# Dynamic convolution: mixed weights stationary with 512 pixels moving, taps in five products, gates of all images ahead of the loop

## The diff under test

The gates of all 16 images are computed ahead of the loop: 128 products for the channel means, one product that spreads and sums the shares, one sigmoid. The shift of the batch norm is computed there too, for all images at once, with the output channels on the partitions.

In the loop the mixed weights are the stationary operand (128 x 64) and 512 pixels of the image move. The two halves of an image go to the output partitions 0 to 63 and 64 to 127, which are two column tiles of the array. A fourth copy of the image, one row higher, stands beside the third, so that two taps of the last column share a product, and five products replace six. ScalarE applies scale, shift and relu in one instruction. The result has channels on the partitions and is transposed back by four transposes, and VectorE adds it to the state. The loop takes two images a turn with two buffers each, and the transposes and the copies of the next pair are put among the convolutions of this one. Counters of earlier stages are used again.

The function before is shown above in full, so runs of removed lines and most empty lines are left out here.

```diff
+        kernel_w = k.sbuf(ctx, f"{name}_kernel_w", [P, kernels, products, C])
+        att_w = k.sbuf(ctx, f"{name}_att_w", [C, 1, kernels])
+        columns = k.sbuf(ctx, f"{name}_columns", [P, kernels + 4])
+        gates = k.sbuf(ctx, f"{name}_gates", [P, B, kernels])
+        shares = k.sbuf(ctx, f"{name}_shares", [C, B, kernels])
+        inv = k.sbuf(ctx, f"{name}_inv", [P, 1])
+        shift = k.sbuf(ctx, f"{name}_shift", [P, B])
+        stage = k.sbuf(ctx, f"{name}_stage", [P, 2, TILES, 2, C])
+        image = k.sbuf(ctx, f"{name}_image", [P, 2, 2, padded, W])
+        mix_w = k.sbuf(ctx, f"{name}_mix_w", [P, 2, products, C])
+        result = k.sbuf(ctx, f"{name}_result", [P, 2, HALF])
+        image_ps = k.psum(ctx, f"{name}_image_ps", [P, 2, N])
+        conv_ps = k.psum(ctx, f"{name}_conv_ps", [P, 2, HALF])
+        back_ps = k.psum(ctx, f"{name}_back_ps", [P, 2, HALF])
+        biases = columns[:, 0:kernels]
+        gamma, beta, run_mean, run_var = (columns[:, kernels + n:kernels + n + 1] for n in range(4))
+        load_constants(k, [(kernel_w[:], w["L3_conv_weight"]), (att_w[:, 0, :], w["L3_conv_att_w"]),
+                           (columns[:], w["L3_conv_columns"])])
+        pooled, shares_ready, gates_ready = (k.counter(f"{name}_{n}") for n in ("pooled", "shares_ready", "gates_ready"))
+        deviation = k.counter(f"{name}_deviation")
+        prepared = k.counter(f"{name}_prepared", 0)
...
+            @block.tensor
+            def _(pe):
+                for b in range(B):
+                    for j in range(TILES):
+                        last = nc.tensor.matmul(conv_ps[0:C, 0, b:b + 1], k.normed[:, b * TILES + j, :],
+                                                c["ones"][:, 0:1], start=(j == 0), stop=(j == TILES - 1))
+                last.then_inc(pooled.sem, 1)
+                pe.wait_ge(*shares_ready.at(1))
+                nc.tensor.matmul(back_ps[:, 0, 0:B * kernels], c["ones"][0:C, :],
+                                 shares[:].rearrange("c b k -> c (b k)"), start=True, stop=True).then_inc(gates_ready.sem, 1)
+            @block.scalar
+            def _(act):
+                act.wait_ge(*prepared.at(1))
+                nc.scalar.activation(run_var, run_var, ACT.Sqrt).then_inc(deviation.sem, 1)
+                act.wait_ge(*gates_ready.at(1))
+                nc.scalar.activation(gates[:].rearrange("p b k -> p (b k)"), back_ps[:, 0, 0:B * kernels],
+                                     ACT.Sigmoid, scale=1.0 / N).then_inc(gates_ready.sem, 1)
             @block.vector
             def _(dve):
                 step = Chain(prepared, dve)
                 v = nc.vector
                 v.memset(image[:], 0.0)
...
+                step.then(v.tensor_scalar(run_var, run_var, 1e-5, None, ALU.add))
+                dve.wait_ge(*deviation.at(1))
+                step.then(v.reciprocal(inv[:], run_var))
+                step.then(v.tensor_tensor(inv[:], inv[:], gamma, ALU.mult))
+                dve.wait_ge(*pooled.at(1))
+                v.tensor_tensor(shares[:], over(conv_ps[0:C, 0, 0:B], kernels), att_w[:].to_broadcast([C, B, kernels]),
+                                ALU.mult).then_inc(shares_ready.sem, 1)
+                dve.wait_ge(*gates_ready.at(2))
+                step.then(v.tensor_scalar(shift[:], gates[:, :, 0], biases[:, 0:1], None, ALU.mult))
+                for n in range(1, kernels):
+                    step.then(v.scalar_tensor_tensor(shift[:], gates[:, :, n], biases[:, n:n + 1], shift[:],
+                                                     ALU.mult, ALU.add))
+                step.then(v.tensor_scalar(shift[:], shift[:], run_mean, inv[:, 0:1], ALU.subtract, ALU.mult))
+                step.then(v.tensor_scalar(shift[:], shift[:], beta, None, ALU.add))
...
         @block.gpsimd
         def _(gp):
             staged.open_with(gp)
...
+            with gp.Fori(0, pairs) as pair:
+                for which in range(2):
+                    gp.wait_ge(*turned.before(pair, which + 1))
+                    for copy in range(2):
+                        last = nc.gpsimd.tensor_copy(stage[:, which, :, copy, :], k.normed[:, batch(2 * pair + which), :])
+                    last.then_inc(staged.sem, 1)
         @block.tensor
         def _(pe):
...
+            def turn(pair, which):
+                pe.wait_ge(*staged.now(pair, which + 1))
+                pe.wait_ge(*image_ready.before(pair, 4 * which + 4))
+                k.settle(pe)
                 for j in range(TILES):
...
+                    last = nc.tensor.transpose(image_ps[:, which, j * P:j * P + P],
+                                               stage[:, which, j].rearrange("p a c -> p (a c)"), c["ident"][:])
+                last.then_inc(turned.sem, 1)
+            def convolve(pair, which):
+                pe.wait_ge(*image_ready.now(pair, 4 * which + 4))
+                pe.wait_ge(*weights_ready.now(pair, which + 1))
+                pe.wait_ge(*result_ready.before(pair, which + 1))
+                for n in range(products):
+                    slot, y = (0, n) if n < side else (1, 2 * (n - side))
+                    for half in range(2):
+                        top = y + half * H // 2
                         last = nc.tensor.matmul(
...
+                            conv_ps[half * C:half * C + C, which, :], mix_w[:, which, n, :],
+                            image[:, which, slot, top:top + H // 2, :].rearrange("c h w -> c (h w)"),
+                            start=(n == 0), stop=(n == products - 1))
                 last.then_inc(conv_done.sem, 1)
+            def give_back(pair, which):
+                pe.wait_ge(*result_ready.now(pair, which + 1))
+                pe.wait_ge(*added.before(pair, which + 1))
+                k.settle(pe)
+                for j in range(TILES // 2):
+                    last = nc.tensor.transpose(back_ps[:, which, j * P:j * P + P],
+                                               result[:, which, j * P:j * P + P], c["ident"][:])
+                last.then_inc(returned.sem, 1)
+            def both(pair, more):
+                convolve(pair, 0)
+                if more:
+                    turn(pair + 1, 0)
+                convolve(pair, 1)
+                give_back(pair, 0)
+                if more:
+                    turn(pair + 1, 1)
+                give_back(pair, 1)
+            for e in (turned, conv_done, returned):
+                e.open_with(pe)
+            turn(0, 0)
+            turn(0, 1)
+            with pe.Fori(0, pairs - 1) as pair:
+                both(pair, True)
+            both(pairs - 1, False)
         @block.scalar
         def _(act):
...
+            def lay(pair, which):
+                act.wait_ge(*turned.now(pair, which + 1))
+                act.wait_ge(*conv_done.before(pair, which + 1))
+                for copy in range(side + 1):
+                    x, higher = min(copy, side - 1), copy // side
+                    rows = slice(copy % 2 * C, copy % 2 * C + C)
                     to, source = shifted(x - side // 2)
-                    nc.scalar.activation(image[rows, x // 2, side // 2:side // 2 + H, to],
-                                         image_ps[rows].rearrange("c (h w) -> c h w", w=W)[:, :, source],
+                    top = side // 2 - higher
+                    nc.scalar.activation(image[rows, which, copy // 2, top:top + H, to],
+                                         image_ps[rows, which, :].rearrange("c (h w) -> c h w", w=W)[:, :, source],
                                          ACT.Copy).then_inc(image_ready.sem, 1)
...
+            def finish(pair, which):
+                act.wait_ge(*conv_done.now(pair, which + 1))
+                act.wait_ge(*returned.before(pair, which + 1))
+                nc.scalar.activation(result[:, which, :], conv_ps[:, which, :], ACT.Relu, scale=inv[:, 0:1],
+                                     bias=shift[:, bass.ds(2 * pair + which, 1)]).then_inc(result_ready.sem, 1)
+            def both(pair, more):
+                for which in range(2):
+                    finish(pair, which)
+                    if more:
+                        lay(pair + 1, which)
+            for e in (image_ready, result_ready):
+                e.open_with(act)
+            lay(0, 0)
+            lay(0, 1)
+            with act.Fori(0, pairs - 1) as pair:
+                both(pair, True)
+            both(pairs - 1, False)
         @block.vector
         def _(dve):
...
+            v = nc.vector
+            def prepare(step, pair, which):
+                dve.wait_ge(*conv_done.before(pair, which + 1))
                 for n in range(kernels):
+                    gate = gates[:, bass.ds(2 * pair + which, 1), n]
                     if n == 0:
-                        mixed = v.tensor_scalar(mix_w[:], kernel_w[:, 0], gate[:, 0:1], None, ALU.mult)
+                        mixed = v.tensor_scalar(mix_w[:, which], kernel_w[:, 0], gate, None, ALU.mult)
                     else:
```

(114 more changed lines are left out.)

14 lines of the change are left out of this document (3 added, 11 removed).

## The program it belongs to

```python
def _L3_conv_ref(x, att_w, weight, bias, gamma, beta, run_mean, run_var):
    pooled = x.mean(axis=(2, 3))
    att = jax.nn.sigmoid(pooled @ att_w.T)
    agg_w = jnp.einsum('bk,koipq->boipq', att, weight)
    agg_b = att @ bias

    def conv_one(xi, wi):
        return lax.conv_general_dilated(xi[None], wi, window_strides=(1, 1), padding=((1, 1), (1, 1)), dimension_numbers=('NCHW', 'OIHW', 'NCHW'))[0]
    out = jax.vmap(conv_one)(x, agg_w) + agg_b[:, :, None, None]
    inv = gamma / jnp.sqrt(run_var + 1e-05)
    out = (out - run_mean[None, :, None, None]) * inv[None, :, None, None] + beta[None, :, None, None]
    return jax.nn.relu(out)
...
x = x + _L3_conv_ref(_ln_c(x), L3_conv_att_w, L3_conv_weight, L3_conv_bias, L3_conv_gamma, L3_conv_beta, L3_conv_run_mean, L3_conv_run_var)
```

## Where the time went without the edit

| what | value |
|---|---|
| median of 3 runs | 21036.72 us (21034.91 to 21149.48) |
| the profiled execution's own time | 21047.15 us |
| its span | 21045.3 us |
| PE, PEld busy over the span | 17006.5 us (81%), 12267.5 us (58%) |
| DVE, ACT, POOL busy over the span | 14265.1 us (68%), 4534.2 us (22%), 6836.6 us (32%) |

### One profiled run, no edit

One profiled execution on the slowest core, in us unless ns is written; L12 is line 12 of the kernel. 1 busy time (PEld: TensorE's weight loads), 2 busy tenths in 40 slices (PEclk: granted clock), 3 DMA queues, 4 the chain that ended last, 5 costly groups with the idle time before them and its releaser, 6 DMA issues. The chain is left out here.

```text
span 21045.3 us, 382676 instructions
## 1 busy us (share of the span) xinstructions
PE 17006.5 (81%) x151985; PEld 12267.5 (58%) x151985; DVE 14265.1 (68%) x26618; ACT 4534.2 (22%) x7052; POOL 6836.6 (32%) x6489
## 2 busy tenths in 40 slices
PE   0777777699789898898988989889898668987585
PEld 0554555433378778787786877868778334443262
DVE  1666666622378878788787887878878388888213
ACT  0555555422210100101001011010110212221212
POOL 0000000000056656566565665656656100000000
PEclk9888888899899999999999999999999689988555
DMA  6000000000022222122221222212212000000000
GB/s 24 2 2 2 2 2 2 3 0 0 12 50 59 50 54 62 47 60 52 53 63 43 61 53 53 63 44 61 55 51 62 15 3 0 0 0 1 6 0 12
DMA packets 617331, 621.50 MB, mean 30 GB/s; under 512 B 412090, under 2 KB 513955, under 8 KB 615019
## 3 DMA queue, kind: packets, MB, share of 16 engines
q0 software_dynamic: 262144, 516.30, 9.2%
q1 hardware_dynamic: 353462, 81.59, 3.3%
HBM read 567.50 MB, written 29.95 MB: 28 GB/s over the span
## 5 line engine op out<-in xcount | busy, mean ns | idle before, releaser
L1805 PE MATMUL def_selected_ps<-def_parts,def_onehot 128*128 128x192 bf16 (+2 forms) x104448 | 7684.9, 238 | 1135.1 <-DVE def_onehot L2012 1067.0
L1805 PEld LDWEIGHTS def_selected_ps<-def_parts,def_onehot 128*128 128x128 bf16 x104448 | 7447.3, 102 | 1451.3 <-DVE def_onehot L2012 1246.6
L2012 DVE TENSOR_SCALAR def_onehot<-def_spread_rows,def_q_of 128x512 bf16<-128x512 f16 x8712 | 2648.1, 374 | 482.6 <-ACT def_spread_rows L1921 335.8
L1921 ACT ACTIVATE def_spread_rows<-def_spread_ps 128x512 f16<-128x512 f32 x1089 | 650.0, 597 | 9237.6 <-PE def_spread_ps L1789 9226.3
L1692 POOL DMA_INDIRECT def_patches<-def2a_table,def_index x1920 | 2058.1, 1072 | 1228.3 <-DVE def_stage L2062 630.2
L1692 POOL DMA_INDIRECT def_patches<-def2b_table,def_index x1920 | 2086.0, 1086 | 1064.4 <-issue 631.7
L1048 PE MATMUL attn_probs_ps<-ident,attn_probs 128*128 128x128 f32 x8192 | 1190.2, 292 | 509.7 <-ACT attn_probs_t L1123 465.7
L2485 DVE SCALAR_TENSOR_TENSOR lin_depthwise<-lin_wide,lin_depth,lin_depthwise 128x1024 f32<-128x1024 f32 x1152 | 1480.3, 1285 | 41.3
L2025 DVE TENSOR_TENSOR def_products<-def_selected_ps,def_share 128x768 f32<-128x768 f32 (+2 forms) x1088 | 870.6, 800 | 885.7 <-PE def_selected_ps L1805 864.0
L1048 PEld LDWEIGHTS attn_probs_ps<-ident,attn_probs 128*128 128x128 f32 x8192 | 948.8, 149 | 882.5 <-ACT attn_probs L1115 771.2
L1191 DVE CUSTOM_DVE_ANT_0 attn_logits<-attn_scores,attn_bias 128x1024 f32<-128x1024 f32 x1024 | 1252.7, 1225 | 225.7 <-PE attn_scores L1037 206.7
(11 more groups left out here) (369 smaller groups left out, 19688.3 us busy)
## 6 DMA issues: line engine op xcount, KB each, us to landing
def_patches<-def2a_table,def_index POOLq DMA_INDIRECT x1920
def_patches<-def2b_table,def_index POOLq DMA_INDIRECT x1920
def_patches<-def1a_table,def_index POOLq DMA_INDIRECT x896
def_patches<-def1b_table,def_index POOLq DMA_INDIRECT x896
attn_bias<-bias_table SPq DMA_DIRECT2D x128, 60.0 KB
def2a_table<-def_stage SPq DMA_DIRECT2D x32, 192.0 KB
def_raw<-def2a_table SPq DMA_DIRECT2D x8, 768.0 KB
def2b_table<-def_stage SPq DMA_DIRECT2D x32, 192.0 KB
```

Of the source, the lines that this page charges most:

```text
L1805: last = nc.tensor.matmul(selected_ps[:, slot, j * s.spacing:j * s.spacing + s.patch], onehot[:, slot, q, j * P:j * P + P], parts[:, v.whi ...
L2012: last = v_.tensor_scalar(onehot[:, slot, q, :], spread_rows[:, slot, :], q_of[:, q:q + 1], None, ALU.is_equal)
```

## A guess before measuring

TensorE's products and weight loads were taken to set the loop's pace. Pooling, gates and first pair, 136 us of images and 5 us drain make 187 us against 668 plus some 5 us, giving 20560 us, range 20495 to 20740 us.

## On the chip

New time over old: 0.9742, so faster.

The changed kernel took 20517.21 us (median of four runs, 20504.42 to 20533.77) for 21035.82 us before (four runs); the ratio is 0.9742, with a 95% interval of 0.9708 to 0.9776. The forecast was 20560 us, between 20495 and 20740 us.

The account below looks back on a forecast made before the run.

Parts of the forecast that it names:

- What ends in the stage comes off the end: Whole launch: stages follow one another, so the dynamic convolution loop's saving shortens the launch, a gain near 480 us.
- The pace of the old convolution: Old loop: TensorE's products and weight loads set the pace, 29.64 of 41.78 us an image, 48 products as 96 passes.
- The clock: New loop: granted clock 0.50 before; long moving operands without gaps may raise it and halve the 18.5 or 9.3 us.
- The column tiles: New convolution: 20 passes cost 18.5 us in a row at low clock, 9.3 us if both tiles run side by side.
- 46 us ahead of the loop: Ahead of the new loop: pooling 30 us, gate chain about 6 us, first pair's transposes and copies 10 us.
- The time of an image, 8 to 9 us: New loop: likeliest time of one image, 16 of them 136 us, with ScalarE and VectorE hidden behind TensorE.
- the case with the high clock and the tiles side by side: New loop: both helping and ScalarE near the limit, an image takes 6.5 us, gain over 510 us.
- the cases without: New loop: with low clock and no overlap an image takes 21.5 us and the gain is 285 us.
- 925 ns: New convolution: pass length taken from the next stage's passes of this size with 64 output columns; 20 passes an image.
- the best case: New loop: high clock and tiles side by side, ScalarE near the limit, 6.5 us an image, gain over 510 us.
- the 673 us assumed: Old stage: sixteen images at 668 us and some 5 us of preparation before them.
- The way to be slower: New loop: column-tiled f32 products take twice the passes serially, all else exposed, 45 us an image, about 21130 us; slower 0.01.

## Review

### Why the prediction was right in direction and low in size

The main cause of the gain, with its numbers: the stage of the dynamic convolution went from 724.5 us to 177.7 us, because an image takes 5.97 us for 41.78 us. By far the most of it, 467 us, came from products that all fill the 128 rows of the array and from work laid so that TensorE has no gaps, together with the full clock that came only where both held. The runs below separate this, all measured by the length of the stage. Each kernel between the first and the last was run once; the launch is that run's, for the first and the last the median of four.

| kernel | stage, us | launch, us | granted clock in the loop |
|---|---|---|---|
| before: work in a row, three of six products with 64 rows | 724.5 | 21035.82 | 0.50 |
| before, all products with 128 rows | 582.1 | 20912.13 | 0.50 |
| changed pipeline, old operands, two of five products with 64 rows | 489.8 | 20874.58 | 0.50, but for the first products |
| changed pipeline, old operands, all products with 128 rows | 257.4 | 20671.96 | 1.00 from the second image |
| the change, its work put in a row again | 289.4 | 20636.86 | between 0.50 and 1.00, 0.85 on average |
| the change, the halves one behind the other | 217.9 | 20522.87 | 1.00 |
| the change | 177.7 | 20517.21 | 1.00 |

The launches differ by other amounts than the stages, because the time outside the stage moved between 20303 and 20413 us from run to run. The two kernels with the old operands in the changed pipeline do not compute the convolution (pixels and channels land exchanged, and the one with 64 rows leaves half of two taps out); they measure the pace alone.

Filling the rows in the kernel before gave 142.5 us. The pipeline alone (gates ahead, two images in flight, five products for six) gave 234.7 us. Both together gave 467.1 us, 89.9 us more than their sum, and only both together, among the kernels that keep the image stationary, held the clock at 2.4 GHz for 1.2 GHz. So 85% of the gain of 546.8 us needs neither the exchange of the operands nor the column tiles. Exchange and column tiles gave at most the last 79.7 us (the kernel without them still transposes its result back, some 10 us in all, which it would not need); 40.2 us of them went away again when the halves were convolved one behind the other, where a few passes of the two tiles still overlapped.

**What ends in the stage comes off the end.** The prediction held that the stages follow one another, so that the loop's saving is the launch's. It was right: behind the stage both kernels need 482 us. That the median of the launch fell so near the forecast is in part luck: outside the stage the profiled run of the changed kernel took 33 us longer than that of the kernel before, which hid a part of the gain. With the stage's 547 us alone the launch would have come to some 20490 us, below the forecast range (an estimate, 21036.72 less 546.79).

**The pace of the old convolution.** The prediction said that TensorE's products and their weight loads set it, in 96 passes of 309 ns. Nearly a third of that was something else. With the same loads of 128 columns, but 128 rows in every product, a pass of the old kernel took 216 ns. What it lost was the change between products of 128 and of 64 rows, some 190 ns each time, which the diff removes by laying a fourth copy of the image. The new convolution was costed from passes of another stage, so this did not enter the sum.

**The clock.** The prediction said that long moving operands without gaps may raise the clock, and priced it as a chance. It did reach 1.00, but 2 us ahead of the first convolution, behind sixteen transposes of 128 columns in a row. In the two kernels of the changed pipeline with the image stationary it rose at the same place. What differed was whether it stayed. With 512 columns moving and no gaps it stayed to the end. With 64 columns moving it fell 1.3 to 1.5 us into the first convolution; with full rows it came back at the second image and stayed, with half rows among them it did not come back in 400 us. With 512 columns moving but gaps of 4.4 to 4.8 and 1.2 us an image it alternated, and a convolution took 6.21 us or more for 4.51 us. So the reason given, long moving operands without gaps, was not the only way to the full clock. Why the products of 64 columns lost it at first and what brought it back is not shown, and each of these kernels was run once. The Trainium skill (TensorE: Matmul & The Clock Gate, Why this matters for your kernels) advises to keep TensorE busy continuously to get the full rate. The runs agree as far as this: with the old operands and full rows the clock was 0.50 where 12 us of gaps and short work stood between the convolutions, and 1.00 where they were closed. They differ in that this was not enough: TensorE was busy for 100 of 100 us, with half-row products among the others, at 0.50, and pooled for 27 us without a gap at 0.50.

**The column tiles.** The prediction took side by side as possible and did not commit. Twenty passes of 512 columns took 4.51 us when neighbours lay in different column tiles and 7.14 us when only those at the seam of the two halves did. The Trainium skill (TensorE: Matmul & The Clock Gate, Part 3: Packing small matmuls — row/col tiling) says that products whose outputs lie in different column groups run concurrently; the trace agrees, also for f32 products of 64 output columns.

**The term that was mis-sized.** The prediction's sum had 46 us ahead of the loop, 16 times 8.5 us in it, and 5 us behind. Measured were 39 us from the first pooling product to the first convolution, 92 us to the last product, and 3 us. The time of an image, 8 to 9 us, was the step that failed. Measured were 5.97 us, 4.51 us of convolution and about 1.5 us of transposes. The forecast was put between the case with the high clock and the tiles side by side and the cases without, and both held in full. The passes behind it were read too long as well: 925 ns is the mean length of a pass in the next stage, where passes overlap, and its 128 passes kept TensorE busy for 96.4 us, 753 ns each. In the new loop two passes, one in each column tile, begin every 0.43 us. Even the best case was put at 6.5 us, near ScalarE's limit, but ScalarE's four copies and relu took 4.85 us and hid, so TensorE's 5.97 us decided. So the loop took 44 us less than forecast. The stage gained 547 us, where the forecast's terms give 486 us (it said near 480 us) and its best case over 510 us. The other 17 of the 61 us are 7 us less ahead of the loop, 2 us less behind it, and 8 us more in the old stage and its preparation than the 673 us assumed. The measured medians differ by 519 us, because the time outside the stage moves by tens of us from run to run.

**The way to be slower** was double passes of column-tiled f32 products, with all else exposed. There are 20 passes an image, as counted, they run side by side, and nothing of it came.

Not shown is how the pipeline's 234.7 us divide among gates ahead, overlap and the sixth product. With the changed products put back in a row the stage grew by 111.7 us; that is the price of the row beside the fast convolution, and no run gives it beside the slow one.

### What to carry to other kernels

Before trusting a busy TensorE, look at the granted clock of the stretch: here an engine busy for all of 100 us ran at half rate, and one token that filled the rows of half the products gave 142 us. Products that leave half of the rows idle, in turn with full ones, can be padded with zeros or paired with another tap, so that the row count does not change from one to the next. Outputs of 64 channels fit two column tiles, and neighbouring products should lie in different ones (4.51 for 7.14 us here). And where a part of the launch that nobody touched moves by 110 us from run to run, a change of 40 us is read from its own stage: the launch showed 6 us of it.

### What the runs showed of the hardware

- f32 passes of 64 moving columns began every 213 ns at the clock 0.50 and every 112 ns at 1.00, with 128 rows in all products. Behind a change of the row count between 128 and 64, either way, the two passes of the next product began 350 and 267 ns after the pass before, at 0.50. Passes in turn thus took 309 ns on average (before) and 291 ns (changed pipeline). That products padded with rows of zeros take less time together than without them was not expected. The Trainium skill (TensorE: Matmul & The Clock Gate, Part 3, The mechanism) says that weight loads are pulled ahead of running products when their row groups do not conflict or when they go to the background weight buffer, and that in traces they overlap running products only when the row groups differ. Here f32 loads of 333 ns and products of 421 ns on the same rows began every 213 ns, so by the records they overlap; against the second statement the measurement decides.
- The granted clock after different work, one run each: 1.00 was reached behind sixteen transposes of 128 columns without a gap; it held through 92 us of products of 512 columns with transposes among them; it was lost within 1.5 us of products of 64 columns, came back after 17 us with full rows, and did not in 400 us with half rows among them; 27 us of products of one column stayed at 0.50.
- Passes of the next column tile start early even behind a row of passes of their neighbour: with one half behind the other 20 passes took 7.14 us where 20 steps of 0.43 us are 8.6 us.
